# Three GpSimd elementwise instructions of a decoder kernel, each issued as four over a quarter of the columns

## The diff under test

`split_queries`, `split_context` and `normalize` run on GpSimd. Each of their tensor_tensor instructions becomes four over a quarter of the columns (224 of 896 queries, 3 of 12 context tiles, 4 of 16 heads); the last of the four raises the semaphore.

```diff
-                pool.tensor_tensor(q_lo[par][:], q_all[:, b, :], q_hi[par][0:C, :].bitcast(F32),
-                                   ALU.subtract).then_inc(qlo_ready, 1)
+                for n in range(4):
+                    cols = slice(Q // 4 * n, Q // 4 * (n + 1))
+                    last = pool.tensor_tensor(q_lo[par][:, cols], q_all[:, b, cols], q_hi[par][0:C, cols].bitcast(F32),
+                                              ALU.subtract)
+                last.then_inc(qlo_ready, 1)
...
-                pool.tensor_tensor(cn_lo[par][:, :, 0:C], ctx_nat[:, par], cn_hi[par][:, :, 0:C].bitcast(F32),
-                                   ALU.subtract).then_inc(nat_ready, 1)
+                for n in range(4):
+                    tiles = slice(KT // 4 * n, KT // 4 * (n + 1))
+                    last = pool.tensor_tensor(cn_lo[par][:, tiles, 0:C], ctx_nat[:, par, tiles],
+                                              cn_hi[par][:, tiles, 0:C].bitcast(F32), ALU.subtract)
+                last.then_inc(nat_ready, 1)
...
-                pool.tensor_tensor(u_norm[:, :, par, 0:S], u[0:C, :].rearrange("c (h i) -> c h i", h=H),
-                                   rsum_all[:].rearrange("c (h i) -> c h i", h=H), ALU.mult).then_inc(unorm_ready, 1)
+                for n in range(4):
+                    heads = slice(H // 4 * n, H // 4 * (n + 1))
+                    last = pool.tensor_tensor(u_norm[:, heads, par, 0:S],
+                                              u[0:C, :].rearrange("c (h i) -> c h i", h=H)[:, heads],
+                                              rsum_all[:].rearrange("c (h i) -> c h i", h=H)[:, heads], ALU.mult)
+                last.then_inc(unorm_ready, 1)
```

## What the kernel has to compute

```python
q = x @ Wq
k = context @ Wk
v = context @ Wv
...
sim = jnp.einsum('bhid,bhjd->bhij', q, k) * SCALE
attn = jax.nn.softmax(sim, axis=-1)
out = jnp.einsum('bhij,bhjd->bhid', attn, v)
out = out.transpose(0, 2, 1, 3).reshape(B, Nq, INNER_DIM)
return out @ Wo + bo
...
x = _layernorm(x + _L0_xattn_ref(x, ctx_768, L0_xattn_Wq, L0_xattn_Wk, L0_xattn_Wv, L0_xattn_Wo, L0_xattn_bo), axis=-1)
```

## The kernel as it stood

| what | value |
|---|---|
| time, median of 3 runs | 413.91 us (412.2 to 415.63) |
| the profiled execution's own time | 412.44 us |
| its span in the profile | 410.6 us |
| PE busy | 375.9 us (92%) |
| DVE busy | 300.2 us (73%) |
| ACT busy | 226.7 us (55%) |
| POOL busy | 86.3 us (21%) |
| granted TensorE clock, mean | 0.962 |

### Its profile

One profiled execution on the slowest core, in us unless ns is written; L12 is line 12 of the kernel. 1 busy time (PEld: TensorE's weight loads), 2 busy tenths in 40 slices (PEclk: granted clock), 3 DMA queues, 4 the chain that ended last, 5 costly groups with the idle time before them and its releaser, 6 DMA issues.

```text
span 410.6 us, 6309 instructions
## 1 busy us (share of the span) xinstructions
PE 375.9 (92%) x1981; PEld 313.6 (76%) x1981; DVE 300.2 (73%) x462; ACT 226.7 (55%) x315; POOL 86.3 (21%) x95
## 2 busy tenths in 40 slices
PE   4999869898999899999998998999989989999964
PEld 2668748686888688788886886988868878888853
DVE  1787778597789768967898789669977896655422
ACT  1555436663676467635764766357636763577600
POOL 8348240220013120400321204003302040002000
PEclk9999959998999899999999999999989999999995
DMA  7710000100002000200010002000200000001000
GB/s 186 176 50 2 1 0 2 56 2 0 0 3 76 14 2 3 91 0 2 0 66 24 0 0 90 0 0 0 77 13 0 0 34 0 0 2 50 1 2 6
DMA packets 8469, 10.61 MB, mean 26 GB/s; under 512 B 2820, under 2 KB 6460, under 8 KB 8452
## 3 DMA queue, kind: packets, MB, share of 16 engines
q1 hardware_dynamic: 7310, 9.30, 7.7%
q10 hardware_dynamic: 1142, 1.09, 1.0%
HBM read 10.08 MB, written 0.25 MB: 25 GB/s over the span
## 4 chain that ended last, share of the span: by engine, by line
PE 80%; issue 8%; DVE 8%; ACT 2%; DMA 1%; POOL 0%; DVEq 0%; POOLq 0%; SPq 0%
PE sc L1011 31%; PE acc L1011 30%; PE mx L1011 15%; PE mx L1089 2%; DVE max_part L860 2%; DVE x L808 1%; DVE p_lo L877 1%; DMA x_sb<-in_x_dram 1%; ACT ct_hi L609 1%; DVE phi L758 1%; DVE feat_max L748 0%; DMA q_hi<-max_row 0%; ACT p_full L641 0%; DVE merged L792 0%; PE acc L1265 0%
## 5 line engine op out<-in xcount | busy, mean ns | idle before, releaser
L641 ACT ACTIVATE p_full<-sc 125x896 f32<-125x896 f32 x96 | 88.4, 920 | 120.1 <-PE sc L1011 119.9
L877 DVE TENSOR_TENSOR p_lo<-p_full,p_hi 125x896 fp32r<-125x896 f32 x96 | 124.6, 1298 | 18.7 <-ACT p_hi L646 17.5
L860 DVE TENSOR_REDUCE max_part<-mx 128x1 f32<-128x500 f32 x168 | 110.3, 674 | 26.4 <-PE mx L1011 23.9
L646 ACT ACTIVATE p_hi<-sc 125x896 fp32r<-125x896 f32 x96 | 87.5, 912 | 0.0
L1011 PE MATMUL mx<-ct_hi,q_hi 96*128 96x500 f32 x168 | 68.9, 410 | 12.2 <-DVE max_part L860 11.6
L1011 PE MATMUL acc<-p_hi,cn_hi 125*97 125x448 f32 x192 | 73.7, 384 | 0.0
L1011 PE MATMUL sc<-q_hi,ct_hi 97*125 97x448 f32 x192 | 72.9, 380 | 0.3 <-DMA q_hi<-max_row 0.3
L1011 PE MATMUL acc<-p_hi,cn_lo 125*97 125x448 f32 x192 | 71.2, 371 | 0.0
L1011 PE MATMUL acc<-p_lo,cn_hi 125*97 125x448 f32 x192 | 71.1, 371 | 0.0
L1011 PE MATMUL sc<-q_hi,ct_lo 96*125 96x448 f32 x192 | 71.0, 370 | 0.0
L1011 PE MATMUL sc<-q_lo,ct_hi 96*125 96x448 f32 x192 | 70.7, 368 | 0.0
(11 more groups left out here) (197 smaller groups left out, 378.7 us busy)
## 6 DMA issues: line engine op xcount, KB each, us to landing
ctx_nat<-in_ctx_dram SPq DMA_DIRECT2D x8, 562.5 KB
rsum_all<-rsum_dram SPq DMA_DIRECT2D x7, 336.0 KB, 3.0
wq_nat<-in_L_xattn_Wq_dram ACTq DMA_DIRECT2D x1, 512.0 KB, 5.9
wo_nat<-in_L_xattn_Wo_dram SPq DMA_DIRECT2D x1, 512.0 KB, 11.3
wk_nat<-in_L_xattn_Wk_dram ACTq DMA_DIRECT2D x1, 384.0 KB, 8.2
wv_nat<-in_L_xattn_Wv_dram SPq DMA_DIRECT2D x1, 384.0 KB, 9.2
x_sb<-in_x_dram SPq DMA_DIRECT2D x2, 112.0 KB
ffn_int<-in_L_ffn_w_gate_dram SPq DMA_DIRECT2D x1, 192.0 KB, 8.3
```

The costliest lines, as they stand in the source:

```text
L641: act.activation(p_full[t % 2][:].rearrange("k (s q) -> k s q", s=2), sc[t % 2][0:KP, :, 0:QH], ACT.Exp)
L646: act.activation(p_hi[t % 3][:].rearrange("k (s q) -> k s q", s=2), sc[t % 2][0:KP, :, 0:QH], ACT.Exp).then_inc(phi_ready, 1)
L860: dve.tensor_reduce(max_part[:, j, c:c + 1], mx[at % 2][:, 0:KC], AX.X, ALU.max).then_inc(mx_freed, 1)
L877: dve.tensor_tensor(p_lo[t % 3][:], p_full[t % 2][:], p_hi[t % 3][:].bitcast(F32), ALU.subtract).then_inc(plo_ready, 1)
```

## Forecast, written ahead of the run

TensorE was taken to bound the loop, with VectorE close behind. Stalls of 10 us, clock 3 us and setup 2 us sum to 15 us, from 413.91 to 399 us, range 394 to 406 us.

## On the chip

The edit saved 4.4% of the run time.

The kernel became faster: 395.99 us median (395.0 to 397.19, 4 runs) against 413.06 us (411.82 to 415.63, 4 runs) for the kernel before beside it. The ratio is 0.9556 with a 95% interval of 0.9508 to 0.9603.

The account below looks back on a forecast made before the run.

Parts of the forecast that it names:

- exclude each other for whole instructions: Loop: VectorE's p_lo beside GpSimd's context split takes 3.32 us instead of 1.08, each subtraction keeping the other out throughout.
- let in at the first boundary: Loop: p_lo gets in between the split's quarters, its delay falling from 2.24 us to about 0.55 us, unfelt by TensorE.
- The extra fixed costs of GpSimd: Loop: GpSimd's results are due a block later, so the added instructions' fixed costs are off the path.
- 10 us of stalls back: Loop: seven context splits at 1.66 us stall TensorE for 11.6 us, of which 10 us return.
- The clock: Loop: TensorE's granted clock, if it fell after two or three of the seven stalls, gives back 3 us.
- setup 2 us: Setup: VectorE's three normalizations beside two long GpSimd instructions give back 2 us of their 5.32 us.
- The way to the other side: Loop: GpSimd keeps VectorE out through four back-to-back instructions; p_lo waits as now, fixed costs come on top, 417 us.

## Afterwards

### Why the prediction was right

The main cause: in each of the seven blocks that prepare a next one, VectorE's subtraction p_lo came 0.1 to 0.2 us after GpSimd's 2.45 us split of the context had begun and was held until its end (3.24 to 3.32 us instead of 1.08). VectorE then gave blocks of maxima back too late, and TensorE, the bound of the loop, stood still. Two kernels show it from two sides: with only the context's split in quarters the kernel took 397.21 us against 412.43, and with nothing cut but the split started after that p_lo it took 395.44 us against 414.45, and its loop 307.27 us instead of 324.32. The cure is not tied to the split alone: with it left whole and GpSimd's other two operations in quarters the median was 403.57 us. In the one trace of that kernel three of the seven p_lo ran ahead of the split.

- The prediction said that p_lo and GpSimd's subtraction exclude each other for whole instructions. Right: p_lo ended 0.95 to 1.0 us after the whole split before, after the first half in four of seven blocks when the split was in halves (in the other three it went ahead of the split), and after one or two quarters when it was in quarters, each time in the trace. The Trainium skill, "SBUF — State Buffer", section "Who interferes with whom", states it as a rule: a VectorE instruction with two SBUF inputs and a GpSimd instruction that reads SBUF contend for a shared pair of ports, and the later one waits for the whole instruction of the earlier. The traces agree, with 3.32 us for a p_lo of 1.08 us beside a split of 2.45 us. The same section has it that reductions on VectorE don't contend; here they took 0.68 us beside the split.
- It expected p_lo to be let in at the first boundary, 0.55 us late. That held in two of the seven blocks: in the first, p_lo got in after the first quarter of the split (1.51 us), in the second, at the boundary ahead of the split (1.32 us). In the other five p_lo took 2.00 to 2.02 us, 0.93 us late, because it missed one boundary, from GpSimd's multiply (the last block's sums with the reciprocals) to the split. Two things went otherwise than forecast. First, the multiply in quarters took longer (2.54 to 2.88 us, 2.12 to 2.50 before), so in the six blocks that have one p_lo now came 0.3 us ahead of the split. The extra fixed costs of GpSimd, which the prediction put off the path, shifted this meeting, though TensorE never waited for GpSimd's results in the loop. Second, a boundary can be missed without that shift: with only the split in quarters, two p_lo were let in after its first quarter and five after its second. With all three operations in quarters TensorE still waited 1.9 us in all, where the prediction left 1.6 us.
- It expected 10 us of stalls back. The blocks give that: a block free of stalls took 32.81 us (the fourth, with the split in twelve pieces), the same block 34.74 before and 33.45 after, so a whole collision cost 1.93 us and one with quarters 0.64. Seven times 1.93 less five times 0.64 is 10.3 us, less about 0.2 for the two others. The size was right partly by two errors that cancel, which is luck: the stall cost more than the 1.66 us of idle time read for it, and a rest stayed in five blocks.
- The clock was the term that was mis-sized: 3 us expected, about 4.7 measured. In the trace before, the granted clock fell after the stalls of the first, second and sixth block. In the second TensorE had stood still for 1.67 us up to 136.4 us; from 138 to 140 us the clock was 0.50, the lower of its two levels (1.2 of 2.4 GHz), and from 141 us full again. After the stall of the third block (1.66 us) it stayed full; why is open. The three blocks lost 1.5, 1.6 and 1.6 us beyond the 1.93 (each against its length with the split in twelve pieces, 34.29, 35.51 and 32.82 us). In the kernel after, the clock stayed at full speed through the loop. The prediction took two or three falls; there were three.
- For setup 2 us were expected and 1.85 measured, though not for that reason alone, which is luck again: the normalizations gained 3.1 us and the first inputs came some 1.3 us later in the profiled execution. The last 0.8 us, at the end, were not foreseen. There the same 19 matmul records took 4.11 instead of 4.96 us, at a granted clock of 0.75 instead of 0.54. Why the clock was higher there stays open; with the split only started later, the end kept its 11.76 us.
- The way to the other side was that GpSimd would keep VectorE out through back-to-back instructions, for 417 us. That is real but partial: with the context's split whole and the multiply in quarters, one p_lo was held through the rest of the multiply and the whole split, 5.18 us. Quarters make such a miss cheap (0.7 us) rather than rare.

With the loop's 14.74 us, setup's 1.85 and the end's 0.81, the traces account for 17.4 us; the medians of the timed runs differ by 17.1, where 15 were forecast.

### What to carry to other kernels

Where a GpSimd instruction that reads SBUF runs beside a VectorE instruction with two SBUF inputs, look in the timeline for VectorE instructions several times their usual length that end just behind GpSimd's, and follow who waits for VectorE next: an engine that was busy for 21% of the time and off the critical path cost 4% here. Not every hold costs: before, six p_lo were held for 0.5 to 1.0 us beside GpSimd's split of the queries, and TensorE did not wait. There are two cures. One is to cut GpSimd's instruction (0.14 us of GpSimd's time per further piece; the context's split in twelve pieces gave 388.57 us, in quarters 395.99). The other is to start it by a semaphore just after the VectorE instruction that it would meet (395.44 us with nothing cut). In the loop alone the later start gave back 17.05 us and quarters 14.74, but it left setup as it was; both together were not tried. A stall of TensorE should be priced with the clock that may fall behind it: three of seven here, 1.6 us each.

### What was not expected of the hardware

- A boundary between two back-to-back GpSimd instructions does not always let a waiting VectorE instruction in. With all three operations in quarters, VectorE missed the boundary between multiply and split in five blocks and took it in one (p_lo of 1.32 us), each time issued about 0.37 us ahead of it; the first block has no multiply. What decides it isn't settled: no run here isolates it.
- The order of VectorE's p_lo and GpSimd's split seems to make a lottery of the time: with the context's split whole and the rest in quarters, five executions spread over 13 us (399.65 to 412.78), while with the split ordered by a semaphore four lay within 0.6 us. That the spread comes from which splits collide is read from the one trace, where four of seven did; the others have no trace.
- In setup VectorE's normalizations, which have one tensor input, took long like p_lo, and one of them beside an instruction that only writes: before, the third ended only behind a GpSimd memset of 1.34 us that began at 54.63 us (TensorE took its result at 56.12 us). With the split in the loop started later, where setup is as before, the last of them again ended 0.15 us behind that memset (56.10 after 55.95 us). That the memset held it is read from these two traces; no run moved it.
